# Experts' gate and up products with the weights held and the rows streaming

## The edit

Gate and up products now hold a block of the expert's weights (128, 128 or 96 inner channels) and stream the 128 turned rows, so that the product has inner channels on the partitions. The gated product can then be the down product's held operand as it is: the three turns on TensorE, the VectorE copy and their semaphores go. Sigmoid and multiplication run in two parts, 128 x 256 and 96 x 128.

```diff
@@ -1867,6 +1867,7 @@
     ORDER = (NM - 1, *range(NM - 1))
     SHB = 3
     RING, AHEAD, YRING = 8, 6, 3
+    PARTS = ((P, slice(0, (NM - 1) * P)), (MC[NM - 1], slice((NM - 1) * P, NM * P)))
     DOWN_FIRST = NB - 1
     ROUND = 1.5 * 2 ** 23
     rows_x = nc.dram_tensor("expert_rows", [ENTRIES * P, C], BF16, kind="Internal").ap()
@@ -1921,9 +1922,8 @@
         late[0] = gu_at
         x_row = [later(f"x_row{s}", [P, C], BF16) for s in range(RING)]
         x_t = [later(f"x_t{s}", [P, KT, P], BF16) for s in range(2)]
-        sig = [later(f"sig{s}", [P, INNER]) for s in range(2)]
+        sig = [later(f"sig{s}", [P, NM * P]) for s in range(2)]
         he = [later(f"he{s}", [P, NM * P], BF16) for s in range(2)]
-        he_t = [later(f"he_t{s}", [P, NM, P], BF16) for s in range(2)]
         y_row = [later(f"y_row{s}", [P, C], BF16) for s in range(YRING)]
         assert late[0] <= gu_at + 2 * KT * (2 * INNER + EXPERTS) * 4
         peak, total, inverse = (b.sb(n, [P, TT]) for n in ("peak", "total", "inverse"))
@@ -1973,11 +1973,9 @@
         owner_ready, row_ready = b.sem("owner_ready"), b.sem("row_ready")
         sd_done, sd_taken = b.sem("sd_done"), b.sem("sd_taken")
         res_loaded = [b.sem(f"res_loaded{i}") for i in range(NB)]
-        he_clear = b.sem("he_clear")
         x_row_in = [b.sem(f"x_row_in{s}") for s in range(RING)]
         x_t_done, x_t_ready, up_done, esig_ready = (b.sem(n) for n in ("x_t_done", "x_t_ready", "up_done", "esig_ready"))
-        he_ready, he_t_done, he_t_ready, down_done, y_ready = (
-            b.sem(n) for n in ("he_ready", "he_t_done", "he_t_ready", "down_done", "y_ready"))
+        he_ready, down_done, y_ready = b.sem("he_ready"), b.sem("down_done"), b.sem("y_ready")
         y_out = [b.sem(f"y_out{s}") for s in range(YRING)]
         y_loaded = [b.sem(f"y_loaded{i}") for i in range(NB)]
         diag_ready, mixed, added = b.sem("diag_ready"), b.sem("mixed"), b.sem("added")
@@ -2144,8 +2142,9 @@
                 s = (n + 1) % 2
                 act.wait_ge(up_done, n + 1)
                 if n >= 2:
-                    act.wait_ge(he_ready, n - 1)
-                act.activation(sig[n % 2][:, :], gate[s][:, 0:INNER], ACT.Sigmoid).then_inc(esig_ready, 1)
+                    act.wait_ge(he_ready, (n - 1) * 2)
+                for rows, cols in PARTS:
+                    act.activation(sig[n % 2][0:rows, cols], gate[s][0:rows, cols], ACT.Sigmoid).then_inc(esig_ready, 1)
                 if n >= 2:
                     take_y(n - 2)
             for n in range(TILES - 2, TILES):
@@ -2316,25 +2315,20 @@
                 if q < 2:
                     pe.wait_ge(sd_taken, len(EARLY_DOWN))
                 else:
-                    pe.wait_ge(he_ready, q - 1)
+                    pe.wait_ge(he_ready, (q - 1) * 2)
                 pe.wait_ge(x_t_ready, q + 1)
-                for k in range(KT):
-                    pe.matmul(gate[s][:, 0:INNER], x_t[q % 2][:, k, :], e_gu[:, e, 0, k, :], start=k == 0, stop=k == KT - 1)
-                    mm = pe.matmul(up[s][:, 0:INNER], x_t[q % 2][:, k, :], e_gu[:, e, 1, k, :], start=k == 0, stop=k == KT - 1)
+                for which, bank in enumerate((gate[s], up[s])):
+                    for m, rows in enumerate(MC):
+                        for k in range(KT):
+                            mm = pe.matmul(bank[0:rows, m * P:(m + 1) * P], e_gu[:, e, which, k, m * P:m * P + rows],
+                                           x_t[q % 2][:, k, :], start=k == 0, stop=k == KT - 1)
                 mm.then_inc(up_done, 1)
 
-            def turn_he(q):
-                pe.wait_ge(he_ready, q + 1)
-                at_least(pe, he_t_ready, q)
-                for m in range(NM):
-                    mm = pe.transpose(aux_b[1][:, m * P:(m + 1) * P], he[q % 2][:, m * P:(m + 1) * P], ident_b[:, :])
-                mm.then_inc(he_t_done, 1)
-
             def down(q, e):
-                pe.wait_ge(he_t_ready, q + 1)
+                pe.wait_ge(he_ready, (q + 1) * 2)
                 at_least(pe, y_ready, q - 1)
                 for m, rows in enumerate(MC):
-                    mm = pe.matmul(dn[q % 2][:, :], he_t[q % 2][0:rows, m, :], e_d[0:rows, e, m, :],
+                    mm = pe.matmul(dn[q % 2][:, :], he[q % 2][0:rows, m * P:(m + 1) * P], e_d[0:rows, e, m, :],
                                    start=m == 0, stop=m == NM - 1)
                 mm.then_inc(down_done, 1)
 
@@ -2347,18 +2341,15 @@
                 gate_up(q, own[q])
                 if q + 1 < TILES:
                     own[q + 1] = expert_of(q + 1)
-                if q >= 1:
-                    turn_he(q - 1)
                 if q >= 2:
                     down(q - 2, own[q - 2])
                 if q + 2 < TILES:
                     turn_x(q + 2)
-            turn_he(TILES - 1)
             down(TILES - 2, own[TILES - 2])
             down(TILES - 1, own[TILES - 1])
 
             final_bank = [gate[0], up[0], gate[1], up[1]]
-            pe.wait_ge(he_ready, TILES)
+            pe.wait_ge(he_ready, 2 * TILES)
             pe.wait_ge(diag_ready, ENTRIES)
             for n, t in enumerate(LATE_TILES):
                 shared_down(t // TT, t % TT, final_bank[n], False)
@@ -2599,35 +2590,25 @@
             place_rows()
             for n in range(10, len(EARLY_DOWN)):
                 take_down(n)
-            for s in range(2):
-                dve.memset(he[s][:, INNER:], 0.0).then_inc(he_clear, 1)
-            dve.wait_ge(he_clear, 2)
-
             def take_x(q):
                 dve.wait_ge(x_t_done, q + 1)
                 at_least(dve, up_done, q - 1)
                 dve.tensor_copy(x_t[q % 2][:, :, :].rearrange("p k n -> p (k n)"), aux_b[0][:, 0:KT * P]).then_inc(x_t_ready, 1)
 
-            def take_he(q):
-                dve.wait_ge(he_t_done, q + 1)
-                at_least(dve, down_done, q - 1)
-                dve.tensor_copy(he_t[q % 2][:, :, :].rearrange("p m n -> p (m n)"), aux_b[1][:, 0:NM * P]).then_inc(he_t_ready, 1)
-
             take_x(0)
             take_x(1)
             for q in range(TILES):
                 s = (q + 1) % 2
-                dve.wait_ge(esig_ready, q + 1)
-                at_least(dve, he_t_done, q - 1)
-                dve.tensor_tensor(he[q % 2][:, 0:INNER], up[s][:, 0:INNER], sig[q % 2][:, :], ALU.mult).then_inc(he_ready, 1)
-                if q >= 1:
-                    take_he(q - 1)
+                at_least(dve, down_done, q - 1)
+                for part, (rows, cols) in enumerate(PARTS):
+                    dve.wait_ge(esig_ready, q * 2 + part + 1)
+                    dve.tensor_tensor(he[q % 2][0:rows, cols], up[s][0:rows, cols], sig[q % 2][0:rows, cols], ALU.mult)\
+                        .then_inc(he_ready, 1)
                 if q + 2 < TILES:
                     take_x(q + 2)
                 if q < ENTRIES:
                     t, k = q // TOPK, q % TOPK
                     dve.tensor_scalar(diag[:, t, k, :], ident_b[:, :], comb[:, t, k:k + 1], None, ALU.mult).then_inc(diag_ready, 1)
-            take_he(TILES - 1)
 
             def invert(r):
                 at = slice(*ROOTS[r])
```

## The computation

```python
xb = flat.astype(jnp.bfloat16)                      # 2048 x 512
wg, wu, wd = (w.astype(jnp.bfloat16) for w in (w_gate, w_up, w_down))
ge = jnp.einsum('nh,eih->nei', xb, wg)              # 8 experts, 352 inner channels
ue = jnp.einsum('nh,eih->nei', xb, wu)
he = jax.nn.sigmoid(ge) * ue
de = jnp.einsum('nei,ehi->neh', he, wd)
routed = (comb.astype(jnp.bfloat16)[:, :, None] * de).astype(jnp.float32).sum(axis=1)
return x + shared_out + routed
```

## Where the time went without the edit

| what | us |
|---|---|
| median of 3 runs | 1754.37 (1748.22 to 1755.19) |
| the profiled execution's own time | 1755.84 |
| its span in the trace | 1754.1 |
| experts' tiles, about 1585 to 1712 in the span | 127 |
| there: TensorE busy / loads of weights busy | 102.14 / 61.55 |
| there: VectorE / ScalarE / GpSimd busy | 51.10 / 39.30 / 72.16 |
| there: granted TensorE clock, share of full | 0.92 |
| time from start to start of gate and up products, tiles with no pause | 2.23 |

### Its profile

The page is one execution under the profiler, slowest core; times in us unless marked ns, Lnnn a source line. Parts: engine busy times, 40 slices in busy tenths (PEclk is TensorE's granted clock), DMA queues, the critical chain, the costliest instruction groups (busy, mean ns, idle before and its releaser), DMA issues. The chain is left out here.

```text
span 1754.1 us, 22704 instructions
## 1 busy us (share of the span) xinstructions
PE 1508.1 (86%) x7618; PEld 1088.7 (62%) x7632; DVE 1019.1 (58%) x1921; ACT 582.1 (33%) x1027; POOL 511.8 (29%) x399
## 2 busy tenths in 40 slices
PE   6999567889999999998798989999998647888785
PEld 5778456668788788886577744444443535665452
DVE  5878569755544554541333867777772663574435
ACT  4233232432432331430212145555555104322333
POOL 0333349641430430430322221222222011005550
PEclk9999869999999999999799989999999777999987
DMA  5110262212220320410648665666622437412225
GB/s 191 49 49 24 100 213 69 66 43 89 91 84 32 136 96 0 141 51 24 219 173 240 200 172 160 186 175 174 174 90 96 175 144 292 182 72 73 79 76 201
DMA packets 103915, 214.97 MB, mean 123 GB/s; under 512 B 9041, under 2 KB 35025, under 8 KB 103697
## 3 DMA queue, kind: packets, MB, share of 16 engines
q1 hardware_dynamic: 100080, 203.57, 35.4%
q0 software_dynamic: 3744, 10.23, 1.9%
HBM read 153.34 MB, written 60.16 MB: 122 GB/s over the span
## 5 line engine op out<-in xcount | busy, mean ns | idle before, releaser
L805 POOL TENSOR_TENSOR ff_w_lo<-ff_raw,ff_w_hi 128x1024 fp32r<-128x1024 f32 x64 | 167.0, 2611 | 181.5 <-ACT ff_w_hi L847 181.5
L1586 ACT ACTIVATE at_pt<-at_st 128x512 f32<-128x512 f32 (+3 forms) x384 | 164.4, 497 | 147.5 <-PE at_st L1609 146.5
L1026 DVE TENSOR_TENSOR ff_h_lo<-ff_hf,ff_h_hi 128x512 f32 (+1 forms) x64 | 142.0, 2218 | 62.8 <-ACT ff_h_hi L864 62.8
L97 PE MATMUL ff_gate<-ff_x_hi,ff_w_lo 128*128 128x512 f32 x256 | 104.9, 410 | 19.3 <-issue 13.5
L1609 PE MATMUL at_st<-mx_qp,mx_kp 98*128 98x512 f32 (+3 forms) x288 | 103.4, 391 | 17.3 <-ACT at_pt L1586 9.4
L99 PE MATMUL ff_gate<-ff_x_hi,ff_w_hi 128*128 128x512 f32 x256 | 104.1, 407 | 0.0
L98 PE MATMUL ff_gate<-ff_x_lo,ff_w_hi 128*128 128x512 f32 x256 | 104.0, 406 | 0.0
L847 ACT ACTIVATE ff_w_hi<-ff_raw 128x1024 fp32r<-128x1024 f32 x64 | 67.8, 1059 | 99.4 <-PE ff_up L99 84.6
L97 PE MATMUL ff_dn<-ff_down_hi,ff_h_lo 128*128 128x512 f32 x256 | 100.3, 392 | 0.1
L97 PE MATMUL ff_up<-ff_x_hi,ff_w_lo 128*128 128x512 f32 x256 | 100.3, 392 | 0.0
L98 PE MATMUL ff_up<-ff_x_lo,ff_w_hi 128*128 128x512 f32 x256 | 100.2, 392 | 0.0
(11 more groups left out here) (359 smaller groups left out, 3670.6 us busy)
## 6 DMA issues: line engine op xcount, KB each, us to landing
ff_raw<-in_Wug SPq DMA_DIRECT2D x64, 512.0 KB, 3.5
at_raw<-in_expert_gu SPq DMA_DIRECT2D x16, 704.0 KB, 11.5
mx_qp<-q_hi SPq DMA_DIRECT2D x12, 512.0 KB, 5.5
mx_kp<-k_hi SPq DMA_DIRECT2D x12, 512.0 KB, 10.5
at_raw<-in_expert_d SPq DMA_DIRECT2D x8, 768.0 KB, 13.5
expert_gu_bf<-at_cast SPq DMA_DIRECT2D x16, 352.0 KB, 11.4
ex_e_gu<-expert_gu_bf SPq DMA_DIRECT2D x8, 704.0 KB, 7.9
tm_raw_x<-in_xT SPq DMA_DIRECT2D x4, 1024.0 KB, 6.5
```

The costliest lines, as they stand in the source:

```text
L97: pe.matmul(out, cut_l(ll), cut_r(rh), start=first, stop=False, **kw)
L805: pool.tensor_tensor(w[j][1][:, :, :, :], raw[:, j], f32(w[j][0][:, :, :, :]), ALU.subtract)\
L1026: dve.tensor_tensor(h_lo[:, bass.ds(n + j, 1), :], hf[:, j:j + 1, :], f32(h_hi[:, bass.ds(n + j, 1), :]), ALU.subtract).then_inc(h_lo_read ...
L1586: act.activation(pt[:, s % PT, h, off:TB], st[(s * HG + h) % ST][:, off:TB], ACT.Exp, scale=SCALE).then_inc(exp_done, 1)
```

## Expected

The prediction took TensorE's tile, about 2.75 us, just above GpSimd's 2.55, to bound the experts' stage: 39 x 0.2 = 8 us lost, about half returned after pauses, so about +4 us: 1758 us, range 1744 to 1775 us.

## Measured

New time over old: 1.030, so slower.

| | before | after |
|---|---|---|
| median, us | 1753.65 (1748.22 to 1755.19) | 1805.2 (1802.49 to 1806.98) |
| span of the profiled execution, us | 1754.1 | 1801.1 |
| first gate product to last down product of the tiles, us | 1585.9 to 1711 | 1580.3 to 1758 |
| mean time from tile to tile, us | 3.18 | 4.54 |
| shortest time from tile to tile, us | 1.89 | 3.63 |

The changed kernel is slower: the ratio is 1.030, with an interval of 1.029 to 1.032. The time from tile to tile is that from the first gate matmul of one tile to the first of the next, worked out from the starts in the trace (38 such steps). It grew by 1.36 us, and 38 x 1.36 = 52 us, as much as the medians differ (51.6 us). The spans of the two profiled executions differ by 47.0 us only, as the first gate product came 5.6 us earlier in the changed kernel.

What follows compares the result with a forecast made beforehand.

Steps and rivals of the forecast that it cites:

- Eight matmuls become 24, and each register operation adds to the time of its matmul: TensorE, experts' stage: 24 matmuls of 128 columns replace 8 of 352; register operations add up, 0.9 us a tile more.
- the operations run ahead of the stream: Strongest opposite way: TensorE's tile stays near 2.1 us and catches up sooner after pauses, giving back some 8 us: 1746 us.
- An operation adds its recorded 46 ns to 42 ns, so 24 matmuls take 2.1 us: TensorE's expert matmuls: 46 ns address operation plus 42 ns per loaded matmul of 78 columns; 24 take 2.1 us.
- TensorE's tile grows from 2.2 to about 2.75 us: Experts' stage: 0.9 us more for matmuls, less the turns, takes TensorE's undisturbed tile from 2.2 to about 2.75 us.
- GpSimd's two transfers set a floor of 2.55 us a tile and the tile ends just above it, a loss of 8 us: Experts' stage: transfers of 970 and 991 ns plus idle issue make 2.55 us; TensorE's 2.75 adds 0.2 us over 39 tiles.
- The turns cost 0.35 us a tile of TensorE: Three turns a tile taken out on TensorE: their 117 matmuls keep it busy 13.7 us, 0.35 us a tile.
- The shorter chain returns half of the loss in catching up after pauses: From products to down product: the shorter chain returns about half of the 8 us, leaving about +4 us.
- all pauses of the stage down to late work of ScalarE and VectorE: Experts' stage, about 125 us: beyond GpSimd's 100 us, the rest is pauses behind ScalarE and VectorE, not shortened.

## Looking back

### Why the prediction was wrong

The main cause of the loss is TensorE's instruction queue. Every expert matmul takes its weights from an address that depends on a register, and the queue computes that address first (936 operations for the gate and up products, 24 a tile). With 24 short matmuls a tile in place of 8 long ones, these register operations, and behind them the load of the next tile's expert number, no longer fit behind the streams. With the 24 operations taken away alone (expert known at build, the load kept) the changed kernel took 1754.3 us in place of 1805.2, and a tile, from its first gate product to that of the next, 3.29 us in place of 4.54.

- *Eight matmuls become 24, and each register operation adds to the time of its matmul.* Right in kind. The forecast named this as the likely case and the opposite, that the operations run ahead of the stream, as the way to 1746 us; in the changed kernel they did not.
- *An operation adds its recorded 46 ns to 42 ns, so 24 matmuls take 2.1 us.* This is the step that failed first. The operations stand 0.126 us apart in the queue, and 24 x 0.126 = 3.0 us. The recorded duration of an instruction of the queue was taken for its price. The 42 ns it was added to were those of matmuls of 78 columns; without the operations the matmuls of 128 columns stood 56 ns apart, about the 54 of their stream, so that each operation widened the step by 0.070 us and not by 0.046.
- *TensorE's tile grows from 2.2 to about 2.75 us.* It grew to 4.54 us. Besides the size above, two terms were left out: the three operations of the down product, which stand in the same queue (27 x 0.126 = 3.4 us in all), and the load of the expert number. The load was in the kernel before too. In its tiles without a pause it could begin while most of the eight streams of 149 ns were still to start (1632.1 us, seven of eight); what it cost there in other tiles no run measured. With nothing left to run it shows: with all 39 loads moved ahead of the tiles a tile took 3.84 us, so a load costs 0.70 us a tile, 27 us of the 51.6. Operations and load make 4.1 of the 4.54 us; the rest, in which there are four turns of the rows (0.23 us in the chain above) and TensorE's waits for semaphores, was not parted further. With the operations gone the load hides again: kept it came to 1754.3 us, and with a single load for all tiles to 1755.1. The two costs are thus not independent: taking away the operations gives back both.
- *GpSimd's two transfers set a floor of 2.55 us a tile and the tile ends just above it, a loss of 8 us.* The floor is real where GpSimd does not wait: with the expert known at build its transfers out began about 2.57 us apart in such places. But with TensorE's tile at 4.54 us it did not matter; GpSimd waited 96.5 us for results where it had waited 36.5.
- *The turns cost 0.35 us a tile of TensorE.* Too high: turns follow one another about 56 ns apart (four in 0.23 us), so three are 0.17 us, and 24 matmuls of 56 ns are 1.34 us where eight took 1.19. The two cancel. Even without the register operations the changed kernel was no faster than the kernel before (ratio 1.0016, 1.0000 to 1.0031), and with the expert known at build in both it took 1754.3 us against 1748.8: leaving out the turns, the copy and the handovers bought nothing here.
- *The shorter chain returns half of the loss in catching up after pauses.* There was nothing to return: between 1582 and 1757 us the changed kernel's chain of waits is TensorE's work and "issue", time in which TensorE waited for nothing that the profile shows, but for 0.3% on ScalarE.

The most conspicuous new line of the waits view, VectorE waiting 128.1 us for the down products, was not a cause: with four buffers for the gated product in place of two that wait went and the kernel took 1803.6 us.

What sets the 3.2 us of a tile once the register operations are gone is still open. Steps without a pause are 2.2 us there; with the expert known at build, 20% of the chain of waits between 1582 and 1709 us is put down to no engine of this kernel, and no run was made on those pauses. The forecast put all pauses of the stage down to late work of ScalarE and VectorE; in the kernel before, the chain puts 19% of 1585 to 1712 us down to no engine of this kernel either.

### What to carry to other kernels

Where an operand's address depends on a register, count the instructions that the engine's queue must work through for each matmul, and take their price from the distance between starts, not from the recorded duration. Here 24 matmuls with streams of 56 ns were paced by operations 126 ns apart, and the same work in 8 streams of 149 ns hid them. The load into a register cost 0.70 us a tile in that queue, and nothing that shows once the 24 operations were gone (1754.3 us with it, 1755.1 with a single one): here the price of one more instruction depended on how much slack the queue had.

### What the runs showed of the hardware

- Register operations recorded with 46 ns each stood 0.126 us apart in TensorE's instruction queue with a weight load and a matmul between them; without the operations the same pairs stood 0.056 us apart.
- An address held in a register cost nothing that shows once it was there: with the 24 addresses computed once and kept, and the expert's number loaded once, the kernel took 1755.1 us and the matmuls stood 56 ns apart (median).
- Loading one number into a register of TensorE, with the two steps behind it, held its queue for 0.66 us (39 loads in a row) to 0.70 us (the difference a tile), against 0.30 us recorded for the load itself (median 301 ns of 39).
- Matmuls of 128 columns, each with its own weights (128 x 128 or 128 x 96), followed one another 56 ns apart at a granted clock of 1.00. Turns of 128 columns did so 57 ns apart, four in 0.23 us. Both are near the 54 ns that 128 columns come to by the 149 ns of 352, so no time for the weight loads shows.
